# A recommendation tower on one core: where layer 0 of three units and the load of the tower's weights are placed

**Profiler page.** How to read it: one execution, slowest core, us unless ns; L and a number is a source line. 1 busy time by engine, 2 the same in 40 slices (tenths; PEclk the granted TensorE clock), 3 DMA queues, 4 the chain that set the end, 5 groups by cost and what they waited for, 6 DMA issues and landing times.

```text
span 769.6 us, 8009 instructions
## 1 busy us (share of the span) xinstructions
PE 728.1 (95%) x2574; PEld 461.8 (60%) x2574; DVE 690.8 (90%) x515; ACT 408.2 (53%) x570; POOL 575.8 (75%) x452
## 2 busy tenths in 40 slices
PE   0796899999999999999999999999999999999987
PEld 0343466556666666666666666666666666666755
DVE  2227899999999999999999999999999999999894
ACT  1013454656555656656555556556556566565563
POOL 6776688888878887888878887888878878543342
PEclk9999999999999999999999999999999999999999
DMA  5578898888878777898778777888878787875500
GB/s 127 125 184 185 189 221 203 221 203 215 188 162 198 194 186 177 191 215 210 175 170 193 192 190 173 208 214 192 177 173 195 187 189 182 214 204 124 129 2 0
DMA packets 101838, 136.21 MB, mean 177 GB/s; under 512 B 73147, under 2 KB 79726, under 8 KB 89732
## 3 DMA queue, kind: packets, MB, share of 16 engines
q1 hardware_dynamic: 91252, 131.75, 71.0%
q0 software_dynamic: 10240, 2.64, 3.8%
q10 hardware_dynamic: 304, 1.31, 0.7%
HBM read 127.46 MB, written 8.20 MB: 176 GB/s over the span
## 4 chain that ended last, share of the span: by engine, by line
PE 72%; DVE 8%; POOL 6%; DMA 6%; issue 5%; ACT 2%; SPq 0%; DVEq 0%; ACTq 0%
PE cur L554 12%; PE cur L555 12%; PE cur L525 11%; PE cur L545 11%; PE cur L528 8%; PE cur L561 7%; PE cur L535 6%; POOL emb L184 6%; DMA near<-x_dram 5%; DVE zr L468 3%; DVE zs L463 2%; DVE z_lo L476 2%; PE mlp_ps L582 2%; PE mlp_ps L590 1%; POOL z_plo L193 1%
## 5 line engine op out<-in xcount | busy, mean ns | idle before, releaser
L184 POOL DMA_INDIRECT emb<-table,ids_sb x320 | 304.6, 952 | 84.4 <-issue 69.4
L193 POOL TENSOR_TENSOR z_plo<-zr,z_hi 128x1024 fp32r<-128x1024 f32 (+1 forms) x128 | 271.0, 2117 | 98.8 <-ACT z_hi L328 67.0
L323 ACT ACTIVATE z_hi<-zs 128x1024 fp32r<-128x1024 f32 (+1 forms) x128 | 145.2, 1135 | 255.5 <-DVE zs L463 255.5
L554 PE MATMUL cur<-z_hi,w_hi 128*128 128x512 f32 x512 | 254.0, 496 | 0.0
L468 DVE TENSOR_TENSOR zr<-feat_rep,factor 128x1536 f32<-128x1536 f32 (+1 forms) x128 | 206.1, 1610 | 0.0
L555 PE MATMUL cur<-z_hi,w_lo 128*128 128x512 f32 x512 | 202.5, 396 | 0.0
L463 DVE TENSOR_TENSOR zs<-feat_rep,factor 128x1024 f32<-128x1024 f32 (+1 forms) x128 | 173.2, 1353 | 8.0 <-ACT factor L348 4.4
L476 DVE TENSOR_TENSOR z_lo<-zs,z_hi 128x1024 fp32r<-128x1024 f32 (+1 forms) x128 | 172.3, 1346 | 7.7 <-PE cur L561 6.5
L545 PE MATMUL cur<-zr,w_sb 128*128 128x512 f32 x256 | 131.7, 595 | 4.6 <-DVE zr L468 4.5
L328 ACT ACTIVATE z_hi<-zr 128x1024 fp32r<-128x1024 f32 (+1 forms) x128 | 121.3, 948 | 23.6 <-DVE zr L468 19.2
L525 PE MATMUL cur<-z,w_sb 117*128 117x512 f32 x256 | 119.3, 610 | 7.5 <-DVE z L449 7.5
(11 more groups left out here) (51 smaller groups left out, 355.1 us busy)
## 6 DMA issues: line engine op xcount, KB each, us to landing
feat_rep<-x_dram SPq DMA_DIRECT2D x32, 1280.0 KB, 8.7
hid_rep<-h_dram SPq DMA_DIRECT2D x31, 1024.0 KB, 12.8
near<-x_dram SPq DMA_DIRECT2D x32, 936.0 KB
own<-x_dram SPq DMA_DIRECT2D x32, 234.0 KB
hop<-x_dram SPq DMA_DIRECT2D x32, 234.0 KB
emb<-table,ids_sb POOLq DMA_INDIRECT x320
h_dram<-act SPq DMA_DIRECT2D x30, 128.0 KB, 4.4
x_dram<-emb SPq DMA_DIRECT2D x32, 80.0 KB
```

Source lines behind the costliest of these rows:

```text
L184: nc.gpsimd.indirect_dma_start(emb[q][:, g, :], None, table, bass.IndirectOffsetOnAxis(ids_sb[:, k:k + 1], 0)).then_inc(gathered[q], 16)
L193: nc.gpsimd.tensor_tensor(z_plo[k % PLO_BUFS][:, 0:POOL_LO[t], :], zr[n % ZR_BUFS][:, 0:POOL_LO[t], :], z_hi[n % HI_BUFS][:, DVE_LO[t]:SPL ...
L323: nc.scalar.activation(z_hi[n % HI_BUFS][:, 0:DVE_LO[t], :], zs[:, 0:DVE_LO[t], :], ACT.Copy).then_inc(hi_made, 1)
L554: nc.tensor.matmul(cur1[:], w1_hi[:, S_AT[t] + s, :], z_hi[n % HI_BUFS][:, s, :], start=False, stop=False)
```

**Timings so far.**

- median of 3 runs: 769.69 us (768.24 to 775.6)
- the profiled execution, its own time: 771.41 us
- its span: 769.6 us
- granted TensorE clock: 0.996

**Task.**

```python
e = stack([tbl_f[ids[:, f]] for f in range(39)], axis=1)        # (1024, 39, 16) float32
z0 = einsum('bid,bjd->bdij', e, e).reshape(B, 16, 39 * 39)
cur0 = relu(einsum('bdk,kl->bld', z0, W0))                      # W0 (1521, 128)
next_h, direct0 = split(cur0, 2, axis=1)                        # 64 and 64
z1 = einsum('bid,bjd->bdij', e, next_h).reshape(B, 16, 39 * 64)
cur1 = relu(einsum('bdk,kl->bld', z1, W1))                      # W1 (2496, 128)
z = sum(concatenate([direct0, cur1], axis=1), axis=-1)          # (1024, 192)
h = relu(concatenate([z, dense_ctx], axis=1) @ W_top1 + b_top1) # 208 -> 512
y = relu(h @ W_top2 + b_top2) @ W_top3                          # 512 -> 256 -> 1
```

**Change tried.** In units 1, 2 and 3 of the loop, layer 0 of the unit two ahead (3, 4 and 5) moves into the groups of layer 1. `LATE_NEAR` names the group of layer 1 behind which VectorE makes the first product; the second product follows the next group, and TensorE runs layer 0 behind that group too. `FACTORS` and ScalarE's order follow, the sums of layer 0 on VectorE move to later places, and the tower's weights are asked for in unit 3 instead of unit 1.

```diff
@@ -41,6 +41,7 @@
 NPOOLED = len(POOLED)
 ZR_BUFS, HI_BUFS, LO_BUFS, PLO_BUFS = 3, 3, 2, 2
 FIRST_GATHERS, POOL_GATHERS = 46, (2, 3, 3, 4)
+LATE_NEAR = {1: 1, 2: 0, 3: 0}
 
 DIRECT_DENSE = HALF + DENSE
 M1, M2 = TOP1 // P, TOP2 // P
@@ -50,7 +51,8 @@
 for _u in range(UNITS):
     _own, _hop = ([("own", _u + 2, 0)], [("hop", _u + 2, 0)]) if _u + 2 < UNITS else ([], [])
     _hid = [("hid", _u, t) for t in range(TJ)]
-    FACTORS += _hid[:2] + _own + _hop + _hid[2:] if _u == 0 else _own + _hid[:1] + _hop + _hid[1:]
+    _n = LATE_NEAR.get(_u, -1) + 1
+    FACTORS += _hid[:2] + _own + _hop + _hid[2:] if _u == 0 else _hid[:_n] + _own + _hid[_n:_n + 1] + _hop + _hid[_n + 1:]
 FACTOR_AT = {f: k for k, f in enumerate(FACTORS)}
 
 
@@ -289,7 +291,7 @@
                     load_pair(u + 3)
                 if u + 2 < UNITS:
                     store_hidden(u + 2)
-                if u == 1:
+                if u == 3:
                     load_tower()
 
             sp.wait_ge(last_act, GROUPS)
@@ -381,7 +383,46 @@
             relu0(1)
             store_hidden(1)
             move("hid", 0, 0)
+            def unit_late(u):
+                if LATE_NEAR[u] == 1:
+                    move("hid", u, 1)
+                    round_hi(u, 0)
+                    relu1(u - 1)
+                    round_phi(u, 0)
+                    move("own", u + 2, 0)
+                    round_hi(u, 1)
+                    move("hid", u, 2)
+                    round_phi(u, 1)
+                    move("hop", u + 2, 0)
+                    round_hi(u, 2)
+                    move("hid", u, 3)
+                    round_phi(u, 2)
+                    round_hi(u, 3)
+                    round_phi(u, 3)
+                else:
+                    round_hi(u, 0)
+                    relu1(u - 1)
+                    move("own", u + 2, 0)
+                    round_phi(u, 0)
+                    move("hid", u, 1)
+                    move("hop", u + 2, 0)
+                    round_hi(u, 1)
+                    move("hid", u, 2)
+                    round_phi(u, 1)
+                    move("hid", u, 3)
+                    round_hi(u, 2)
+                    round_phi(u, 2)
+                    round_hi(u, 3)
+                    round_phi(u, 3)
+                relu0(u + 2)
+                if u + 1 not in LATE_NEAR:
+                    move("own", u + 3, 0)
+                move("hid", u + 1, 0)
+
             for u in range(UNITS):
+                if u in LATE_NEAR:
+                    unit_late(u)
+                    continue
                 round_hi(u, 0)
                 if u:
                     relu1(u - 1)
@@ -414,7 +455,7 @@
                 round_phi(u, 3)
                 if u == 0:
                     relu0(2)
-                if u + 3 < UNITS:
+                if u + 3 < UNITS and u + 1 not in LATE_NEAR:
                     move("own", u + 3, 0)
                 if u + 1 < UNITS:
                     move("hid", u + 1, 0)
@@ -489,7 +530,25 @@
                 make_z0_far(u)
             sum0(0)
             sum0(1)
+            def unit_late(u):
+                dve.wait_ge(feat_in[u % 2], 16 * (u // 2 + 1))
+                for t in range(TJ):
+                    make_products(u, t)
+                    make_lo(u, t)
+                    if t == LATE_NEAR[u]:
+                        make_z0_near(u + 2)
+                    elif t == LATE_NEAR[u] + 1:
+                        make_z0_far(u + 2)
+                        sum1(u - 1)
+                    if t == 2 and u == 2:
+                        sum0(3)
+                if LATE_NEAR[u] == 0:
+                    sum0(u + 2)
+
             for u in range(UNITS):
+                if u in LATE_NEAR:
+                    unit_late(u)
+                    continue
                 ahead = 0 < u < UNITS - 2
                 if ahead:
                     make_z0_near(u + 2)
@@ -564,6 +623,8 @@
                         pool_lo(u, t)
                     if u == 0 and t == 1:
                         layer0(2)
+                    elif u in LATE_NEAR and t == LATE_NEAR[u] + 1:
+                        layer0(u + 2)
 
             def last_top0():
                 pe.wait_ge(sum0_done, UNITS)
@@ -618,7 +679,7 @@
                     mlp2(r)
                 elif r >= 0 and q == 3:
                     mlp3(r)
-                if 0 < u < UNITS - 2:
+                if max(LATE_NEAR) < u < UNITS - 2:
                     layer0(u + 2)
                 layer1(u)
             pe.wait_ge(sum1_done, UNITS)
```

**Forecast.** VectorE and TensorE were taken to share the limit. With 4.0 us saved and about 1.7 given back, 769.7 less 2.3 gave 767.4 us, with 765.0 to 771.0 holding it 8 times in 10.

**After the run.** The kernel now needs 0.61% more time.

| | before | after |
|---|---|---|
| median | 771.62 us (12 runs, 767.57 to 775.6) | 777.05 us (12 runs, 771.89 to 779.07) |
| ratio to before, 95% interval | | 1.0061 (1.004 to 1.0082) |
| the profiled execution, its own time | 771.41 us | 778.32 us |
| its span | 769.6 us | 776.5 us |

The kernel became 0.61% slower, 4.7 us of 771.6. (Every ratio in this text is the one measured for the kernel against runs of the kernel before made beside it; it is not the quotient of the two medians, which lie 5.4 us apart here.) The page of the changed kernel: busy us by engine, and the slices of TensorE and VectorE.

A forecast was written before the change was run, and what follows sets the result against it.

The forecast's parts named there:

- Both engines share the limit: From 314 us TensorE never idle, VectorE 3.1 us in 186; the change acts between 85 and 160 us, where both have holes.
- The 2.71 us wait for near of unit 3: VectorE's 2.71 us wait goes, since unit 1 begins with two groups that need only what is there.
- the 1.32 us for near of unit 5: Most of VectorE's 1.32 us wait goes, with the tower's weights gone from ahead of the copy and a group in front.
- The uncovered copy of cur1: Without layer 0 covering ScalarE's copy, TensorE idles an estimated 0.8 us in each of units 1 to 3, up to 2.4.
- A wait of up to 2 us for near: In unit 4, unit 6's copy has some 9 us instead of 13, so a wait up to 2 us may return.
- Sum: 4.0 saved, 1.7 given back: Whole kernel: 4.0 us saved, about 1.7 given back; 769.7 less 2.3 gives 767.4 us.
- stated worst case: Unit 6's copy and the uncovered ScalarE copies take more than 4.0 us, say 3.5 and 2.4: then 771.6 us.

**Why the prediction was wrong.**

The prediction was 767.4 us, a gain of 2.3, in a range of 765.0 to 771.0; measured were 777.05 us against 771.62, a ratio of 1.0061 (1.004 to 1.0082), a loss of 4.7 us. The sum started from 769.7 us, the median of three runs of the kernel before, where twelve gave 771.62; these 1.9 us are part of the distance in microseconds and no part of the wrong sign.

**The main cause.** In units 1, 2 and 3 the changed kernel lets VectorE make the near product of layer 0 (2.3 us) ahead of a group of layer 1, while TensorE's own list of work has layer 0 only behind that group. TensorE therefore stands 1.44, 2.14 and 2.14 us, 5.7 us in all, with a product lying ready that it is not yet allowed to use. With the near tiles of layer 0 put directly behind the group where VectorE has just made them, and nothing else changed, these idle times went and the ratio to the kernel before fell from 1.0061 to 0.9988 (0.9959 to 1.0016); TensorE's idle time from 85 to 314 us was 4.7 us before, 8.6 with the change and 4.7 with this new order. The same edit tried a second time, on a changed kernel in which ScalarE moves the hidden factor before the activation of layer 0, took the ratio from 1.0074 (1.0041 to 1.0107) to 1.0003 (0.998 to 1.0027) and the idle time from 9.8 to 5.5 us. With layer 0 late in unit 1 alone the ratio was 1.0006 (0.998 to 1.0031).

Point by point:

- *Both engines share the limit, and the holes that the change can reach lie before 160 us.* Right. TensorE is busy all but 0.1 us from 200 to 700 us in both kernels, so what is lost before comes out at the end.
- *The 2.71 us wait for near of unit 3 goes.* Right, it went.
- *Most of the 1.32 us for near of unit 5 goes.* It did not in the whole change: 1.67 us stood there instead, no longer for the transfer but for `own`, which ScalarE moved late, behind an activation that itself waited 2.22 us for TensorE. With the weights' move alone in the old kernel the 1.32 us did go, yet TensorE gained nothing: it stood 4.2 us in its rows where it had stood 4.4, with its 1.6 us for GpSimd in that unit still there, and the ratio was 1.0008 (0.9984 to 1.0032).
- *The uncovered copy of cur1 costs 0.8 us in each late unit, up to 2.4 us.* The size was right: 0.78 us, three times. The Trainium skill, in Perfetto Trace Analysis, Optimizing Tensor Performance, says that independent groups of matmuls should rotate through PSUM banks so that the copy out of one overlaps the next. This trace agrees: with layer 0 in `cur0` between two units of `cur1` the copy cost TensorE nothing, and without it 0.78 us.
- *A wait of up to 2 us for near may come back in unit 4, where some 9 us are left for a copy that took up to 15.0.* None came in unit 4: the copy was issued at 149.42 us and used at 159.57, 10.2 us later (13.6 in the kernel before), without a wait, in a stretch with less traffic (162 GB/s in 132.5 to 160 us, where it was 208). One came in unit 5, 1.95 us, and for another reason: with the weights back in unit 1 it was gone, and with the weights moved in the kernel before it did not come, so it takes the late weights and the late layer 0 together. What it cost is less than the runs resolve: with the weights back the ratio was still 1.0049 (1.002 to 1.0077).
- *Sum: 4.0 saved, 1.7 given back.* This is the step that failed. The saving was counted on VectorE and the main cost on TensorE, as though a microsecond of either were the same, and the orders of the two engines were never laid side by side. On TensorE alone the sum is 4.4 us of old idle time taken away, 2.3 us for the copies and 5.7 us for the near products added, with 0.5 us in a later unit: 4.1 us of loss where the ratio gives 4.7. The 5.7 us were missing from the forecast altogether, from its stated worst case too. Nor did VectorE gain its 4.0 us: it was idle 7.3 us from 85 to 314 us before and 11.6 us after, with new waits of 1.21, 2.87, 1.67 and 1.95 us.

The strongest rival was ScalarE's order, since the longest new wait in the trace is VectorE's 2.87 us for a hidden factor behind an activation of layer 0. The Trainium skill, in Perfetto Trace Analysis, Tensor Engine Instruction, states that ScalarE, VectorE and GpSimd are strict FIFO, and the trace agrees that the factor's move, ready to go, did not pass the activation. But with the factor moved first the ratio was 1.0074 (1.0041 to 1.0107), no better: VectorE soon stood 2.55 us for the next factor, and the three idle times on TensorE stayed (2.19, 2.14 and 2.14 us). With layer 0's near tiles early on TensorE and ScalarE's order left alone the 2.87 us fell to 1.19 us by itself.

Why the version with the near tiles early is not faster than the kernel before either: the holes of before are gone, but 2.3 us of uncovered copies, 0.27 us for GpSimd and 1.82 us in unit 4 have come, the same 4.4 us in sum. That these copies would be worth 2.3 us if they were covered was not tried.

**What to carry to other kernels.**

When a block of work is moved on one engine, write the orders of producer and consumer side by side: what a producer makes early must be the next thing that the consumer can take, or its making time becomes the consumer's idle time. Count savings and costs on the same engine, the one that is never idle afterwards; here the removal of a 1.32 us wait of VectorE's for a transfer took nothing off TensorE's idle time in that unit. The longest new wait in a trace is not the cause of the loss for its length: 2.87 us on VectorE were mostly a consequence, and three waits of 1.44, 2.14 and 2.14 us on TensorE were the cause.

**What was not expected of the hardware's behaviour in these runs.**

The idle time at an uncovered copy of 128x512 from PSUM was 0.78 us in every one of the 16 cases in the six traces that have it, whatever happened around it; the copy itself took 0.60 us, so some 0.2 us are hand-over, by estimate.

The granted clock stayed at 1.00, the 2.4 GHz level, through the changed kernel's gaps of 2.14 us. A gap of nearly the same length did not always leave it there. In the kernel before with only the weights moved, TensorE stood 2.22 us until 93.23, and from 94 to 97 us the granted clock was 0.50, the 1.2 GHz level: the matmuls of the near tiles took 5.37 us where they took 3.67 in the kernel before. In the kernel with near tiles early and the hidden factor first it was 0.50 from 132.4 to 135 us, behind idle times of 1.07 and 0.78 us. So a hole can cost more than its length, and the length of the hole alone does not tell whether it will.
